# Attention with 128 heads of width 4: stores in three steps, a turn inside the projection, another division of the splitting

## The diff under test

The four stores of a turn's sums, issued together in the step with k % 4 = 1, are issued one, two and one in the steps with k % 4 = 1, 2 and 3. The products of a turn, which stood ahead of the projection of the step with k % 4 = 0, stand inside it, after two of its four blocks of input rows. In splitting the probabilities, each step had its first tile cast and subtracted by GpSimd, and its second cast by ScalarE and subtracted by VectorE; now odd steps keep that division, and in even steps ScalarE casts both tiles and GpSimd makes both subtractions. V is split in whole contiguous planes in a tile of its own, vt, and six copies then bring the planes to their places in vb; only these copies wait for the products of the turn before. The column of ones moves to the front of V's columns, and the loads of the sums follow it.

```diff
@@ -39,7 +39,7 @@
 AT_PROBS, AT_W, AT_P, AT_KC, AT_CIN, AT_SLOTS, AT_KX, AT_A2 = 65536, 98304, 118784, 136192, 152576, 154624, 195584, 210336
 SPLIT_FROM = 2 * NS
 ROWS = 32
-NV, NL = 2 * HD + 2, 6 * HD + 2
+NV, NL = 2 + 2 * HD, 2 + 6 * HD
 SHIFT = 46.0
 
 
@@ -643,6 +643,7 @@
         o_sb = sb(ctx, "o_sb", [128, 2, S])
         warm = sb(ctx, "warm", [128, 8])
         vb = sb(ctx, "vb", [128, NS, 4, PH, NL], BF16)
+        vt = sb(ctx, "vt", [128, 3, 4 * PH * NS * HD], BF16)
         content = [c[64:128, :].rearrange("p (i n) -> p i n", i=4) for c in (kc, kx)]
         krh = kc[0:64, :]
 
@@ -672,8 +673,8 @@
         mrow_in = at_sems.mrow_in
         st_done = at_sems.st_done
         exp_done = sem("exp_done")
-        hi_done = [sem(f"hi_done{kt}") for kt in range(2)]
-        lo_done = [sem(f"lo_done{kt}") for kt in range(2)]
+        hi_done = [[sem(f"hi_done{kt}{odd}") for odd in range(2)] for kt in range(2)]
+        lo_done = [[sem(f"lo_done{kt}{odd}") for odd in range(2)] for kt in range(2)]
         v_step = sem("v_step")
         v_loaded = sem("v_loaded")
         vx_ready = sem("vx_ready")
@@ -701,10 +702,10 @@
 
                 return k < 0 if self.last else k >= SPLIT_FROM or not self.first
 
-            def parts(self, k):
-
-
-                return self.step(k) - SPLIT_FROM + 1
+            def pairs(self, k):
+
+
+                return self.g * (STEPS // 2) + (k - SPLIT_FROM) // 2 + 1
 
         def groups(eng, body, head, tail):
             at = At(0, True, False)
@@ -780,15 +781,14 @@
                     tiles_stored(sp, stored, range(NE * bp, NE * bp + 8))
                 load_c(sp, c_dram, c_in, at.g if bp else at.g + 1, bp, c_loaded)
 
-            def store_o(at, k):
+            def store_o(at, k, pieces=(0, 1, 2, 3)):
                 bp = (k // NS) % NBP
                 g = at.g if k >= 0 else at.g - 1
                 hold(sp, passed, o_evac, at.turn(k) + 1)
-                for h in range(2):
+                for h, q in ((n // 2, n % 2) for n in pieces):
                     b = 2 * bp + h
-                    for q in range(2):
-                        sp.dma_start(o_dram[bass.ds(g, 1), :, q, :, b * S:(b + 1) * S].rearrange("a e p n -> (a e) p n"),
-                                     o_sb[64 * h:64 * h + 64, q, :]).then_inc(o_stored, 16)
+                    sp.dma_start(o_dram[bass.ds(g, 1), :, q, :, b * S:(b + 1) * S].rearrange("a e p n -> (a e) p n"),
+                                 o_sb[64 * h:64 * h + 64, q, :]).then_inc(o_stored, 16)
 
             def stage_w(g, s, ready):
                 hold(sp, passed, w_ready, ready)
@@ -814,8 +814,8 @@
                 if at.last and k > STEPS:
                     if k in (STEPS + 1, STEPS + 6):
                         store_o(at, k - 6 if k == STEPS + 1 else k - 7)
-                elif k % NS == 1 and at.live(k - 6):
-                    store_o(at, k - 6)
+                elif k % NS and at.live(k - k % NS - 5):
+                    store_o(at, k - k % NS - 5, ((), (0,), (1, 2), (3,))[k % NS])
                 if not at.last:
                     if k in (1, 2):
                         stage_w(at.g + 1, k - 1, NS * at.g + k + 2)
@@ -841,7 +841,7 @@
                             hold(pool, passed, st_done, 2 * u - 6)
                         if at.live(k - 5):
                             if at.split(k - 5):
-                                hold(pool, passed, lo_done[0], at.parts(k - 5))
+                                hold(pool, passed, lo_done[0][1], at.pairs(k - 5))
                             else:
                                 hold(pool, passed, vx_ready, u - 4)
                         if k == 14 and not at.last:
@@ -856,12 +856,15 @@
                     else:
                         whole(at, kk)
                 if at.live(k - 4) and at.split(k - 4):
-                    hold(pool, passed, exp_done, 2 * u - 7)
-                    hold(pool, passed, av_done, u - 7)
-                    nc.gpsimd.tensor_copy(pw[:, s, 0, 0], pf[:, 2 * (k % 2)]).then_inc(hi_done[0], 1)
-                    hold(pool, passed, hi_done[0], at.parts(k - 4))
-                    nc.gpsimd.tensor_tensor(pw[:, s, 0, 1], pf[:, 2 * (k % 2)], pw[:, s, 0, 0],
-                                            ALU.subtract).then_inc(lo_done[0], 1)
+                    odd, n = k % 2, at.pairs(k - 4)
+                    if odd:
+                        hold(pool, passed, exp_done, 2 * u - 7)
+                        hold(pool, passed, av_done, u - 7)
+                        nc.gpsimd.tensor_copy(pw[:, s, 0, 0], pf[:, 2]).then_inc(hi_done[0][1], 1)
+                    for kt in range(1 if odd else 2):
+                        hold(pool, passed, hi_done[kt][odd], n)
+                        nc.gpsimd.tensor_tensor(pw[:, s, kt, 1], pf[:, 2 * odd + kt], pw[:, s, kt, 0],
+                                                ALU.subtract).then_inc(lo_done[kt][odd], 1)
                 if k in (13, 14, 15) and not at.last:
                     refill(at.g + 1, k - 13)
                 if k == 0 and not at.first:
@@ -878,30 +881,30 @@
                     hold(pool, passed, v_loaded, 16 * (at.turn(k) + 1))
                 v = [v_it[:, (k // NS) % 2].rearrange("p (h t) (e s r) -> p t h e s r", t=2, e=PH, s=NS)[:, t, :, :, s, :]
                      for t in range(2)]
-                lo = HD * (s % 2)
+                lo = 2 + HD * (s % 2)
                 nc.gpsimd.tensor_copy(va0[:, s, :, :, lo:lo + HD], v[0])
                 nc.gpsimd.tensor_copy(va1[:, s, :, :, lo:lo + HD], v[1]).then_inc(vx_ready, 1)
 
             def planes(at, k):
 
 
-                first = 8 * (at.turn(k) - SPLIT_FROM // NS)
+                first = 5 * (at.turn(k) - SPLIT_FROM // NS)
                 hold(pool, passed, v_loaded, 16 * (at.turn(k) + 1))
+                left = v_it[:, (k // NS) % 2].rearrange("p n d -> p (n d)")
+                for n in range(3):
+                    nc.gpsimd.tensor_copy(vt[:, n, :], left).then_inc(v_step, 1)
+                    hold(pool, passed, v_step, first + 2 * n + 1)
+                    if n < 2:
+                        nc.gpsimd.tensor_tensor(left, left, vt[:, n, :], ALU.subtract).then_inc(v_step, 1)
+                        hold(pool, passed, v_step, first + 2 * n + 2)
                 hold(pool, passed, av_done, at.step(k))
-                left = v_it[:, (k // NS) % 2].rearrange("p n (e a b r) -> p b a n e r", e=PH, a=2, b=2)
-                kept = vb[:, :, :, :, :].rearrange("p (a b) n e c -> p b a n e c", b=2)
-                for n, at_col in enumerate((0, NV, NV + 2 * HD)):
-                    for b in range(2):
-                        lo = at_col + HD * b
-                        ins = nc.gpsimd.tensor_copy(kept[:, b, :, :, :, lo:lo + HD], left[:, b])
-                        ins.then_inc(v_step if n < 2 else vx_ready, 1 if n < 2 else 2)
-                    if n < 2:
-                        hold(pool, passed, v_step, first + 4 * n + 2)
-                        for b in range(2):
-                            lo = at_col + HD * b
-                            nc.gpsimd.tensor_tensor(left[:, b], left[:, b], kept[:, b, :, :, :, lo:lo + HD],
-                                                    ALU.subtract).then_inc(v_step, 1)
-                        hold(pool, passed, v_step, first + 4 * n + 4)
+                planes_of = vt[:, :, :].rearrange("p l (n e a b r) -> p b l a n e r", e=PH, a=2, b=2, r=HD)
+                kept = vb[:, :, :, :, 2:NL].rearrange("p (a b) n e (l c) -> p b l a n e c", b=2, l=3)
+                for b in range(2):
+                    for n in range(3):
+                        ins = nc.gpsimd.tensor_copy(kept[:, b, n, :, :, :, HD * b:HD * b + HD], planes_of[:, b, n])
+                        if n == 2:
+                            ins.then_inc(vx_ready, 2)
 
             def copies(parity, t):
 
@@ -921,7 +924,7 @@
             pool.wait_ge(vx_filled, 3)
             for t in stationary:
                 for s in range(NS):
-                    one = 2 * HD + s % 2
+                    one = s % 2
                     nc.gpsimd.memset(t[:, s, :, :, one:one + 1], 1.0).then_inc(vx_filled, 1)
             pool.wait_ge(vx_filled, FILLS)
             pool.wait_ge(pre.kr_done, NC)
@@ -1001,7 +1004,7 @@
                     if at.first and k == SPLIT_FROM:
                         tiles_stored(act, stored, range(NC * NE))
                     if not at.first or k >= SPLIT_FROM + 2:
-                        act.wait_ge(lo_done[kt], at.parts(k) - 2)
+                        act.wait_ge(lo_done[kt][k % 2], at.pairs(k) - 1)
                 else:
                     dst = probs[:, k % NS, kt]
                     if kt == 0 and at.live(k - NS):
@@ -1013,8 +1016,10 @@
 
                 v = at.step(k)
                 act.wait_ge(av_done, v - 3)
-                act.wait_ge(exp_done, 2 * v + 2)
-                nc.scalar.activation(pw[:, k % NS, 1, 0], pf[:, 2 * (k % 2) + 1], ACT.Copy).then_inc(hi_done[1], 1)
```

(24 more changed lines are left out.)

## What the kernel has to compute

```python
# x: 8 x 256 x 512; 128 heads of width 4, latent 64, rope width 64
xn = layernorm(x)
c_q, c_kv = xn @ Wq_down, xn @ Wkv_down
q_c = (c_q @ Wq_up).reshape(b, s, 128, 4);  q_r = (xn @ Wq_rope).reshape(b, s, 128, 64)
k_c = (c_kv @ Wk_up).reshape(b, s, 128, 4); v_c = (c_kv @ Wv_up).reshape(b, s, 128, 4)
k_r = xn @ Wk_rope
scores = (q_c . k_c + q_r . k_r) / sqrt(68)          # for each batch and head, 256 x 256
out = (softmax(scores) @ v_c).reshape(b, s, 512) @ Wo
g = silu(ffn(xn))            # three linear layers with a low-rank part, width 1376
return x + out * g
```

## Baseline

| | before |
|---|---|
| median of 3 runs | 2241.81 us (2239.14 to 2242.08) |
| the profiled execution, its own time | 2252.72 us |
| its span | 2250.9 us |
| TensorE matmul busy | 1950.1 us (87%) |
| TensorE weight load busy | 1540.9 us (68%) |
| VectorE busy | 1530.1 us (68%) |
| ScalarE busy | 1286.1 us (57%) |
| GpSimd busy | 1258.3 us (56%) |
| mean granted TensorE clock | 0.951 |
| DMA, mean | 100 GB/s |

### One profiled run, no edit

One profiled execution on the slowest core, in us unless ns is written; L12 is line 12 of the kernel. 1 busy time (PEld: TensorE's weight loads), 2 busy tenths in 40 slices (PEclk: granted clock), 3 DMA queues, 4 the chain that ended last, 5 costly groups with the idle time before them and its releaser, 6 DMA issues.

```text
span 2250.9 us, 41573 instructions
## 1 busy us (share of the span) xinstructions
PE 1950.1 (87%) x12538; PEld 1540.9 (68%) x12538; DVE 1530.1 (68%) x1626; ACT 1286.1 (57%) x1768; POOL 1258.3 (56%) x1412
## 2 busy tenths in 40 slices
PE   8898888888888888888888888888888888877898
PEld 7776766676666766676766766776666676665666
DVE  8566676766676676676766766676677766565665
ACT  6556566656566665656566656566566656544222
POOL 5226566656566565657565656566566656203452
PEclk9999999999999999999999999999999999998999
DMA  8634444434444343434344444344443444454541
GB/s 255 185 80 99 85 97 82 91 81 90 92 90 88 74 99 80 103 78 96 79 88 90 93 87 84 85 84 97 86 97 81 92 84 90 106 127 143 153 145 66
DMA packets 186536, 225.23 MB, mean 100 GB/s; under 512 B 59710, under 2 KB 113758, under 8 KB 186462
## 3 DMA queue, kind: packets, MB, share of 16 engines
q1 hardware_dynamic: 186438, 224.57, 43.3%
q10 hardware_dynamic: 48, 0.03, 0.0%
HBM read 61.26 MB, written 35.65 MB: 43 GB/s over the span
## 4 chain that ended last, share of the span: by engine, by line
PE 32%; SPq 26%; DMA 16%; issue 11%; DVE 7%; ACT 2%; POOL 2%; DVEq 0%; ACTq 0%; POOLq 0%
PE ob L1156 9%; PE pj L1156 8%; DMA slot<-kx 7%; SPq L790 7%; DMA slot<-kc 7%; PE ob L1090 6%; PE sx L1137 6%; SPq L739 5%; SPq L735 4%; DVE slot L1044 4%; SPq L733 3%; DVE pw L1058 2%; DMA x_raw_h<-o_scratch 2%; SPq L758 2%; SPq L764 1%
## 5 line engine op out<-in xcount | busy, mean ns | idle before, releaser
L1036 DVE TENSOR_REDUCE mx<-sx 128x4 fp32r<-128x1024 f32 x512 | 627.2, 1225 | 588.9 <-PE sx L1137 583.2
L1137 PE MATMUL sx<-k,slot 88*128 88x256 f32 x2048 | 357.1, 298 | 214.3 <-DMA slot<-kc 80.3
L1137 PEld LDWEIGHTS sx<-k,slot 88*128 88x128 f32 x2048 | 314.1, 197 | 320.4 <-issue 171.9
L863 POOL TENSOR_TENSOR pw<-pf,pw 128x1024 f16<-128x1024 f32 x232 | 497.3, 2144 | 43.1 <-POOL pw L861 42.9
L861 POOL CAST pw<-pf 128x1024 f16<-128x1024 f32 x232 | 240.7, 1038 | 492.8 <-PE ob L1090 398.4
L1010 ACT ACTIVATE pf<-st 128x1024 f32<-128x1024 f32 x464 | 445.7, 1010 | 2.8
L1124 PE MATMUL st<-slot,k 128*128 128x512 f32 x1024 | 408.5, 399 | 1.9 <-issue 1.9
L1124 PE MATMUL st<-slot,krlh 128*128 128x512 f32 x1024 | 402.1, 393 | 0.0
L954 ACT ACTIVATE slot<-ob 64x512 fp32r<-64x512 f32 x256 | 152.1, 594 | 432.5 <-PE ob L1156 429.4
L1058 DVE TENSOR_TENSOR pw<-pf,pw 128x1024 f16<-128x1024 f32 x232 | 326.4, 1407 | 1.8
L954 ACT ACTIVATE slot<-pj 64x512 fp32r<-64x512 f32 x256 | 151.9, 593 | 252.4 <-PE pj L1156 249.3
(11 more groups left out here) (245 smaller groups left out, 2572.3 us busy)
## 6 DMA issues: line engine op xcount, KB each, us to landing
slot<-slot SPq DMA_DIRECT2D x256, 256.0 KB, 3.1
k<-kc SPq DMA_DIRECT2D x256, 128.0 KB
w_stage<-in_Wq_rope SPq DMA_DIRECT2D x64, 256.0 KB, 4.4
o_scratch<-o_sb SPq DMA_DIRECT2D x256, 64.0 KB
c_scratch<-stage SPq DMA_DIRECT2D x32, 256.0 KB, 3.1
c_in<-c_scratch SPq DMA_DIRECT2D x128, 64.0 KB, 1.9
k<-kc SPq DMA_DIRECT2D x128, 48.0 KB
k<-kx SPq DMA_DIRECT2D x128, 48.0 KB
```

What stands on the lines that cost most here:

```text
L863: nc.gpsimd.tensor_tensor(pw[:, s, 0, 1], pf[:, 2 * (k % 2)], pw[:, s, 0, 0], ALU.subtract).then_inc(lo_done[0], 1)
L1036: nc.vector.tensor_reduce(mx[:, p, lo:lo + 4], sx[:, :, :].rearrange("p a (b k) -> p (a b) k", b=2), axis=AX.X, op=ALU.max).then_inc(red_d ...
L1137: last = nc.tensor.matmul(sx[:, h, qt * S:(qt + 1) * S], slot1[0:KC, s, half, h, qt * 128:qt * 128 + 128], k1[0:KC, s, h, :], start=True, ...
```

## Measured

Faster: a run takes 8.7% less time than it did.

The changed kernel takes 2051.36 us (median of 4 runs, 2043.28 to 2055.82) against 2241.94 us before. The ratio is 0.9132, 95% interval 0.908 to 0.9185: faster by 191 us. The profiled execution took 2049.55 us.

The account below looks back on a forecast made before the run. TensorE was taken to set the pace, at 30.4 us a turn; 1.0 us from the loads and 0.9 us from VectorE's slot, 1.9 us over about 60 turns, gave 2242 - 114 = 2128 us, range 2085 to 2190.

Parts of the forecast that it names:

- forecast gain of 114 us: TensorE's waits in each turn: 1.9 us a turn saved over about 60 turns.
- The wait for the loads: Score products sx waiting for DMAs that load slot, 2.15 us a turn: half, 1.0 us, counted as saved.
- The wait of the products of a turn: TensorE's products of a turn waiting for VectorE's slot, 0.9 us a turn: should go entirely.
- hoped-for help: VectorE loses two of four subtractions a turn, which may shorten small waits for maxima; no size given.
- feared slowing by ScalarE's extra casts: Cast before ScalarE's projection copy holds TensorE 1.06 us in even steps, DMA wait moves: about 2315 us; slower 0.06.

## Afterwards

### Why the direction was right and the gain too small

**The main cause.** The kernel got faster by 191 us because TensorE stopped waiting in one long stretch of each turn, for loads that the sync engine's queue had issued behind four stores, and because its clock then stayed at the upper of its two levels. A turn (four steps, over 55 turns in the middle) went from 30.60 to 27.37 us. Idle time gave 2.2 us of this (4.04 to 1.83) and the clock 1.15 us: time at the lower level fell from 2.54 to 0.25 us a turn, and half of it is lost. The work itself got longer by 0.13 us. With the stores in three steps alone the kernel took 2097.2 us in place of 2249.2, without the wait and with 0.06 us a turn at the lower level.

**The step that failed: only idle time was summed, and the slow products behind it were put at nothing.** The prediction knew one price for a product, 0.23 us, and its sum has no term for the clock. In the trace of before the products behind the wait started 0.43 us apart, at a granted clock of 0.50. The missing term is 1.15 us in some 60 turns, 69 us; with it the forecast gain of 114 us would have been 183 us, against 191 measured. That this comes so near is in part luck: idle time gave 2.2 us a turn and not the 1.9 us forecast, and the longer work took back 0.13 us. That the term is the clock's and answers to idleness is shown without moving any transfer: with six useless products of 0.23 us added into the wait, the kernel before went from 2249.2 to 2181.9 us, at a mean clock of 0.988 in place of 0.951. The Trainium skill, on its page "TensorE: Matmul & The Clock Gate", section "HAM oscillation — how this bites in real kernels", tells of a kernel that waits for a DMA in every round, falls back to the slower clock each time, and pays half of the time it spends there. This trace agrees on the half: 1.27 of the 2.54 us a turn is what the account needs. Here the clock fell in 40 of 55 turns, and not in every one.

**The wait for the loads: half was expected back, and all of it came.** The prediction saw rightly that the load could start only 0.6 us sooner (it starts 0.10 instead of 0.67 us behind the scores it waits for) and left the rest to its landing. In the turns compared the landing went from 4.75 us to at most 3.7 us, and the wait from 2.03 us a turn to 0.02. The stores are what delayed the landing: the copy issued just behind the load landed after 5.24 us (median) with four stores ahead, after 3.04 us once the stores alone were spread, and after 5.04 us when only the products of a turn were moved and the four stores stayed. The page "DMA: Bandwidth & Descriptors" of the Trainium skill, section "Two DMAs through the same engine are not ordered", says that descriptors within one queue of one DMA engine start in order; the later landing behind four stores fits that. The prediction kept half of the wait back because two stores would stand ahead of the loads of a later step. Those loads are hardly waited for. What TensorE's scores wait for now, 0.80 us a turn, is a small transfer behind these two stores, which brings the row maxima to them; but the stores are not the whole reason: in the 27 of 55 turns where a load of weights stands between them and the move the wait is 1.39 us, in the other 28 it is 0.23 us, and with the stores alone spread it was 0.10 us a turn. That TensorE comes to it sooner under the new splitting would explain the rest; no run here tested it. The net is 1.2 us instead of the 1.0 us forecast: a term a little too small.

**The wait of the products of a turn: right.** The wait of the products with V for VectorE, 0.87 us a turn, was to go, and on the matmul side nothing is left of it. But with this part alone the kernel took 2148.3 us, 101 us less, of which the wait itself is about 0.9 us in 60 turns, 54 us. The idle time given back was in fact only 0.69 us a turn, since waits for the maxima that VectorE makes of the row scores grew; the clock, back at its upper level for all but 0.25 us a turn, gave the rest.

**The splitting: the hoped-for help exists, but not by itself.** The new division of the splitting and the new split of V alone made the kernel slower, 2277.7 against 2254.6 us: the waits for VectorE's maxima went from 1.12 to 0.07 us a turn, and TensorE then waited 3.42 instead of 2.03 us for the loads, which landed no sooner, and was at the lower clock for 3.91 instead of 2.54 us. On top of the other two parts the splitting cut the waits for maxima from 2.31 to 0.97 us a turn and brought the 0.80 us for the move of the row maxima: 0.37 us a turn faster by the traces, while the measured times (2070.5 and 2051.4 us) have ratios whose intervals overlap. The feared slowing by ScalarE's extra casts did not come.

**The parts do not add.** The stores alone gave 152 us and the move of the turn's products alone 101 us, 253 together, yet both at once gave 179 us. By the traces the sum of the two is 1.42 us a turn too large: the clock makes 1.12 us of that and idle time 0.48 us, and the work 0.18 us the other way. Each of the two gets the clock back nearly whole, and it can be had only once.

### What to carry to other kernels

Before pricing a wait of TensorE, look at the products right behind it: if they start further apart than the same products elsewhere and the granted clock of the stretch is lower, the wait costs more than its idle time: here 1.27 us a turn of clock on top of 2.9 us of idle time at the two waits, for the loads and for VectorE. The clock came back when either of these two was taken away, and also when one was filled with useless products, but not when only the small waits for maxima went. So gains of single parts must not be added. And a store that nobody waits for is not free in a queue of program order: what counts is which load or small move stands behind it, and what waits for that.

### What was not expected of the hardware

- With the products of a turn alone moved, TensorE still waited 1.37 us a turn for the loads, but spent only 0.25 us a turn at the lower clock; with 2.03 us and the wait for VectorE it was 2.54 us. At waits for the loads of equal length, 1.6 to 2.2 us, the clock fell in 4 of 16 turns with the turn's products moved and in 25 of 27 before. Where between these the clock gives way is not read from these runs.
- Useless products in a wait made the kernel faster by 2.8% (ratio 0.9716, 0.9653 to 0.9779).
- Taking work off VectorE, with the new split of V and the order of stores and turn as before, made the kernel slower by 0.9%: TensorE came 1.3 us sooner to a wait that ended 0.2 us later, and its clock fell for longer (3.91 instead of 2.54 us a turn).
- Stores that nobody waits for delay what is issued behind them: with three of the four taken away from its front, and nothing else moved, the copy behind the load of slot landed after 3.04 us and not 5.24 us.
